# Attention with block masks on eight cores: the copy of two heads' mask rows becomes two copies

## The chip, the cores and the metric

One Trainium2 chip, all eight of its cores, each with its own queries and no exchange between them. The metric is the device time in microseconds (us) of the slowest core, from one launch. The engines are TensorE (PE, with its weight loads as PEld), VectorE (DVE), ScalarE (ACT), GpSimd (POOL) and SyncE (SP), each of which takes its own instructions in order and waits for the others by semaphores.

## What is computed

`out = x + attention(xn) + experts(xn)` with `xn = layernorm(x)`, x of 2048 tokens by 512. Attention has 32 heads of 16 dimensions. The keys are cut into chunks of 64 tokens; each query takes its own chunk and those chunks with the highest products with the chunk's mean key, four in all, and inside them only keys that are not later than itself:

```python
gate = jnp.einsum('bshd,bnhd->bhsn', q, kmean)
gate = jnp.where(future[None, None], NEG, gate)
gate = jnp.where(self_blk[None, None], -NEG, gate)
_, topk_idx = jax.lax.top_k(gate, TOPK)
...
scores = jnp.einsum('bshd,bthd->bhst', q, k) * scale
scores = jnp.where(allowed, scores, NEG)
p = jax.nn.softmax(scores, axis=-1)
o = jnp.einsum('bhst,bthd->bshd', p, v)
```

Then come a root mean square norm of each head's output, a sigmoid gate, the output product with Wo, and a router that picks one of eight rank 64 experts per token.

## The kernel before

Each core holds 256 queries (four chunks of 64) and all 2048 keys. The first half of the kernel (some 150 us) makes the projections, the rotation, the split of q and k into bf16 parts and the experts. The second half is a loop over the 32 heads, written out by hand on every engine, and it is where the change lies.

**Operands.** `qstack` holds for each head 96 rows of query parts (KR = 96) and, in its last 32 partitions, the mask rows: for each query and chunk zero or a large negative number. `kstack` has in the same partitions an indicator of the chunk of each key, so that one product gives the masked score. Row 127 of qstack takes the maximum of a query's scores, so that the exponential is of score minus maximum.

**Two passes over the scores.** `piece(h, n)`, n = 0 to 4 (PE lines 817 and 822), makes masked scores of 127 rows without the maximum; DVE reduces each to its maximum (line 1530) out of two alternating PSUM banks; POOL and DVE (lines 1767 and 1537) bring these maxima into the mask tile `maskq`. PE turns that tile (`max_rows`, line 791) into the PSUM bank MISC. ACT copies it from there into the mask rows of qstack (`max_rows` of ACT, line 1229). Only then can `scores(h, g)`, g = 0 to 2 (lines 840 and 844), make the scores again with the keys in the partitions and the maximum inside. ACT takes `exponential(h, g)` of them (line 1254; 1024, 1024 and 640 columns), and PE multiplies by the values (`values(h, g)`, line 855).

**What one copy serves.** By `rows_of(h)` PE turns the tiles of two heads at once: of head h, whose maximum is now in, and of head h + 2, whose masks have no maximum yet. ACT copies both in one instruction, 32 partitions by 512 columns, and counts `misc_read` up. Four heads (0, 1, 30, 31) have only their own rows, 256 columns. Three of PE's instructions wait for this count: `scores(h, 0)` (line 833, `misc_at("max", h)`), `piece(h + 2, 0)` through `masks_at(h + 2)`, which is the same `misc_at("max", h)` for every head from 4 on (line 810), and, since MISC is one bank, whatever writes MISC next: the next `max_rows` or a `merge` (line 800, the outputs of four heads brought together).

**Order of PE** in round h of the loop: scores(h, 0); piece(h+2, 0); values(h-1, 1); piece(h+2, 1); values(h-1, 2); in some rounds the gate products of four later heads (line 755); scores(h, 1); scores(h, 2); piece(h+2, 2); max_rows(h+1); piece(h+2, 3); values(h, 0); piece(h+2, 4); and in the rounds in which `merge_after(h)` is not None (6, 10, 14, 18, 22, 26, 28, 32) merge.

**Order of ACT** in round h: exponential(h, 0); the two copies of a merge of the round before, if there was one (`merged_rows`, lines 1267 and 1272); `evacuate(h-1)` (line 1262); exponential(h, 1); max_rows(h+1); exponential(h, 2).

So the copy for head h+1 is made in ACT's round h, and PE needs it at the top of its round h+1, twice: for scores(h+1, 0), and directly behind that for piece(h+3, 0). SP loads the parts of kstack four heads ahead, when the scores of a head are done.

Of the kernel before, what the change touches and what calls it, by code (L numbers as in the profile page):

```python
# [9 lines left out]
P = 128  # L10
S = 2048
D = 512
NH = 32
# [11 lines left out]
NQ = S // CORES  # L25
# [4 lines left out]
KR = SLOTS * HD  # L30
# [33 lines left out]
def q_range(j):  # L64

    if j == 0:
        return 0, 128
    if j < 6:
        return 0, 256
    if j < 9:  # L70
        return 0, 192
    if j < 13:
        return 0, 128
    return 64, 128
# [65 lines left out]
def wait(eng, sem, value):  # L140
    if value > 0:
        eng.wait_ge(sem, value)
# [3 lines left out]
def merge_after(h):  # L146


    if h in (NH - HB, NH):
        return h // HB - 1  # L150
    if HB < h < NH - HB and h % HB == 2:
        return h // HB - 1
    return None
# [34 lines left out]
def misc_at(what, i):  # L188
    return MISC_USES.index((what, i))
# [8 lines left out]
def rows_of(h):  # L198

    return (h, h + 2) if h and HB <= h + 2 < NH else (h,)  # L200


def build(nc, x, xt, xq, wqkv, wlr, wg2, wo, wa, wb, onorm, br, rope, ropeq, krows, cbias, fut, perm, identf, identb, tri,
# [8 lines left out]
    with ExitStack() as ctx:  # L212
        def sb(name, shape, dt):
            return ctx.enter_context(nc.sbuf_tensor(name, shape, dt))

        def sem(name):
            return ctx.enter_context(nc.semaphore(name))
# [33 lines left out]
        qstack = sb("qstack", [P, NH, NQ], BF16)  # L251
# [152 lines left out]
        b_init = sem("b_init")  # L404
        misc_done = sem("misc_done")
        misc_read = sem("misc_read")
        tk_step = sem("tk_step")
        mk_step = sem("mk_step")
        mask_ready = sem("mask_ready")
# [50 lines left out]
        def s2_pair(i):  # L460

            b = 2 + 2 * (i % 2)
            return ps[:, b:b + 2, :].rearrange("p b c -> p (b c)")
# [3 lines left out]
        MISCB = MISC.bitcast(BF16)  # L467
# [172 lines left out]
        def _(pe):  # L640
# [184 lines left out]
            def scores(h, g):  # L825

                i = NG * h + g
                wait(pe, exp_done, i - 1)
                if i == 1:

                    pe.wait_ge(e_read, QT)
                if g == 0:
                    pe.wait_ge(misc_read, misc_at("max", h) + 1)
                dst = s2_pair(i)
                for j in PV_ORDER[g]:
                    at, (q0, q1) = TILE_AT[j][1], q_range(j)

                    wide = P if g else 32
                    for r in range(0, P, wide):
                        mm = pe.matmul(dst[r:r + wide, at:at + q1 - q0], kstack[:, h % RING, j * P + r:j * P + r + wide],  # L840
                                       qstack[:, h, q0:q1], start=True, stop=(j > 1), tile_position=(0, r))
                    if j <= 1:
                        for r in range(0, P, wide):
                            mm = pe.matmul(dst[r:r + wide, at + P * j:at + P * j + P], idb[:, r:r + wide], own_sb[:, j, :],  # L844
                                           start=False, stop=True, tile_position=(0, r))
                mm.then_inc(s2_done, 1)
# [200 lines left out]
            for h in range(NH + 1):  # L1047
                if h < NH:
                    scores(h, 0)
# [14 lines left out]
                if h < NH:  # L1064
                    scores(h, 1)
                    scores(h, 2)
# [33 lines left out]
        def _(act):  # L1100
# [123 lines left out]
                nc.scalar.copy(qstack[KR:P, 0:HB, :].rearrange("p h c -> p (h c)"), MISCB[KR:P, :]).then_inc(misc_read, 1)  # L1224

            def max_rows(h):
                act.wait_ge(misc_done, misc_at("max", h) + 1)
                heads = rows_of(h)
                nc.scalar.copy(qstack[KR:P, h:heads[-1] + 1:2, :],  # L1229
                               MISCB[KR:P, 0:NQ * len(heads)].rearrange("p (h c) -> p h c", c=NQ)).then_inc(misc_read, 1)  # L1230

            def hidden(i):

                act.wait_ge(ht_done, i + 1)
                nc.scalar.copy(hm[:, :, i * P:(i + 1) * P], ps[:, 4 + i, :].rearrange("p (k c) -> p k c", k=KT)).then_inc(hm_done, 1)

            def expert_sums(t):
                act.wait_ge(e_done, t + 1)
                nc.scalar.copy(esum[:, t, :], ps[:, 4 + t, :]).then_inc(e_read, 1)
# [4 lines left out]
            hidden(0)  # L1244
            hidden(1)
            max_rows(0)
            for t in range(QT):
                expert_sums(t)

            def exponential(h, g):  # L1250
                i = NG * h + g
                act.wait_ge(s2_done, i + 1)
                wait(act, pv_done, i - PROBS + 1)
                nc.scalar.activation(prob[:, i % PROBS, 0:WIDTH[g]], s2_pair(i)[:, 0:WIDTH[g]], ACT.Exp,  # L1254
                                     scale=float(HD) ** -0.5).then_inc(exp_done, 1)

            def evacuate(h):
                act.wait_ge(pv_done, NG * (h + 1))

                if h >= 2 * HB:  # L1260
                    act.wait_ge(misc_done, misc_at("merge", h // HB - 2) + 1)
                nc.scalar.copy(stage[:, h % (2 * HB), :], PV).then_inc(pv_read, 1)

            def merged_rows(bt):

                act.wait_ge(misc_done, misc_at("merge", bt) + 1)
                nc.scalar.activation(sq_at[bt], MISC[:, 0:NQ], ACT.Square).then_inc(sq_done, 1)
                if bt == NHB - 1:
                    return

                wait(act, u_done, bt - 1)
                nc.scalar.copy(merged[:, bt % 2, :], MISC[:, 0:NQ]).then_inc(misc_read, 1)
# [7 lines left out]
            for h in range(NH + 1):  # L1280
                if h < NH:
                    exponential(h, 0)
                if h and merge_after(h - 1) is not None:
                    merged_rows(merge_after(h - 1))
                if 1 <= h < NH - 2:
                    evacuate(h - 1)
                if h == NH:

                    nc.scalar.activation(scratch, idf[:, 0:1], ACT.Sqrt)
                if h < NH:  # L1290
                    exponential(h, 1)
                if h + 1 < NH:
                    max_rows(h + 1)
                if h < NH:
                    exponential(h, 2)
            merged_rows(NHB - 1)

            last_roots()
# [586 lines left out]
```

## Time and profile before

| what | value |
|---|---|
| time, median of 3 runs | 317.33 us (314.51, 317.33, 319.31) |
| the profiled execution's own time | 313.23 us |
| its span on the slowest core (core 5) | 311.1 us |
| spans of the eight cores | 307.3 to 311.1 us |
| mean granted TensorE clock of the cores | 0.978 to 0.989 |
| copies of line 1229 | 28 of 512 columns, 4 of 256 |

The profile is of one execution on core 5. Times in the rows are microseconds from the start of the span, unless a column says ns. A row of a timeline is a start, a duration, the engine, the line, the operation with its shapes and how many of them are drawn together; in brackets stands how long the engine had been idle before it and who ended that by the profile's reading of semaphores.

### The profile page before, as it was taken

The page shows a single profiled execution, that of the slowest core. Times are in us where ns is not written, and L with a number is a line of the kernel's source. Part 1 is how long each engine was busy: PE and PEld are TensorE (multiplying, and loading weights), DVE is VectorE, ACT ScalarE, POOL GpSimd, SP SyncE. Part 2 cuts the span into 40 slices and gives each one's busy share as a digit, 9 for nine tenths or more (in the row PEclk, how much of TensorE's full clock was granted, in tenths as well). Part 3 has the DMA queues.
Part 4 walks back from the last instruction along what each step waited for, and adds up shares of the span by engine and source line. Part 5 has one row for each costly group of instructions (what it writes and reads, how often), then busy time and mean ns, then how long its engine had stood idle before and what let it go on. Part 6 is the DMA issues. An engine that isn't in the chain of part 4 may idle for free.

```text
span 311.1 us, 9407 instructions; the slowest of 8 cores (307.3 to 311.1 us)
## 1 busy us (share of the span) xinstructions
PE 294.1 (95%) x3868; PEld 212.3 (68%) x3868; DVE 222.2 (71%) x579; ACT 179.6 (58%) x260; POOL 113.8 (37%) x127
## 2 busy tenths in 40 slices
PE   8599899999998958999999999999999999999995
PEld 8276688888866745775366667667666766676674
DVE  0549979958665442565478988989899898876663
ACT  1412536064123235824168888888888888888860
POOL 0001579395477992720003244405040220403140
PEclk9869999999999997999999999999999999999999
DMA  5999990399011865999923324423432332232001
GB/s 133 247 274 262 271 302 8 87 313 330 14 54 49 208 193 94 227 226 194 241 73 103 89 72 103 103 68 92 105 90 74 97 102 79 83 103 55 3 2 67
DMA packets 28778, 41.14 MB, mean 132 GB/s; under 512 B 7600, under 2 KB 18608, under 8 KB 28096
## 3 DMA queue, kind: packets, MB, share of 16 engines
q1 hardware_dynamic: 28736, 40.54, 49.5%
q8 instruction: 31, 0.51, 0.7%
q14 instruction: 11, 0.09, 0.1%
HBM read 32.83 MB, written 7.70 MB: 130 GB/s over the span
## 4 chain that ended last, share of the span: by engine, by line
PE 59%; DVE 2%; POOL 2%; ACT 1%; issue 0%; DVEq 0%; POOLq 0%
PE ps L817 14%; PE ps L840 14%; PE ps L855 12%; PE ps L731 5%; PE ps L955 3%; PE ps L940 2%; PE ps L1042 2%; PE ps L800 2%; PE ps L791 1%; PE ps L844 1%; PE ps L755 1%; POOL arena L487 1%; PE ps L883 1%; POOL arena L1706 1%; PE ps L822 1%; ACT arena L1147 0%
## 5 line engine op out<-in xcount | busy, mean ns | idle before, releaser
L1530 DVE TENSOR_REDUCE arena<-ps 128x1 f32<-128x512 f32 x160 | 104.8, 688 | 24.5 <-PE ps L822 16.8
L1254 ACT ACTIVATE arena<-ps 128x1024 f32<-128x1024 f32 (+1 forms) x96 | 88.0, 918 | 15.1 <-PE ps L840 11.4
L817 PE MATMUL ps<-kstack,qstack 127*32 127x512 bf16 x640 | 73.7, 385 | 0.1
L855 PE MATMUL ps<-arena,vall 128*17 128x256 f32 (+3 forms) x1024 | 62.6, 306 | 0.0
L840 PE MATMUL ps<-qstack,kstack 128*32 128x256 bf16 (+4 forms) x896 | 52.5, 253 | 0.5 <-ACT qstack L1229 0.5
L1767 POOL TENSOR_TENSOR arena<-arena,pick_sb 128x10 f32<-128x10 f32 x32 | 6.5, 204 | 111.1 <-DVE arena L1530 110.6
L840 PEld LDWEIGHTS ps<-qstack,kstack 128*32 128x32 bf16 (+1 forms) x896 | 38.1, 97 | 13.2 <-ACT arena L1254 6.4
L855 PEld LDWEIGHTS ps<-arena,vall 128*17 128x17 f32 x1024 | 35.8, 97 | 5.9 <-issue 0.2
L817 PEld LDWEIGHTS ps<-kstack,qstack 127*32 127x32 bf16 x640 | 24.4, 94 | 21.0 <-DVE arena L1530 17.5
L1142 ACT CAST arena<-arena 128x1024 bf16<-128x1024 f32 (+1 forms) x10 | 9.6, 959 | 40.1 <-POOL arena L1706 40.1
L731 PE MATMUL ps<-wh,xh 128*128 128x512 f32 x64 | 26.6, 415 | 1.4 <-POOL wl L1688 0.8
L731 PE MATMUL ps<-wl,xh 128*128 128x512 f32 x64 | 25.7, 401 | 0.0
L731 PE MATMUL ps<-wh,xl 128*128 128x512 f32 x64 | 25.5, 398 | 0.0
L822 PE MATMUL ps<-tri_sb,idb 128*32 128x64 bf16 x256 | 25.4, 193 | 0.0
L703 PE MATMUL ps<-xh,wh 128*128 128x512 f32 x56 | 22.6, 404 | 1.0 <-DVE kstack L1403 1.0
L703 PE MATMUL ps<-xh,wl 128*128 128x512 f32 x56 | 21.8, 390 | 0.0
L703 PE MATMUL ps<-xl,wh 128*128 128x512 f32 x56 | 21.8, 390 | 0.0
L1409 DVE TENSOR_REDUCE ksum<-arena 128x16 f32<-128x1024 f32 x8 | 9.8, 1220 | 15.4 <-POOL arena L1706 15.4
L1229 ACT COPY qstack<-ps 32x512 bf16<-32x512 bf16 (+1 forms) x32 | 17.6, 552 | 5.4 <-PE ps L791 4.7
L477 POOL TENSOR_TENSOR arena<-arena 128x1024 bf16<-128x1024 f32 (+1 forms) x9 | 19.1, 2118 | 2.7 <-ACT arena L1147 2.3
L487 POOL TENSOR_TENSOR arena<-arena 128x1024 f32<-128x1024 f32 (+1 forms) x9 | 18.4, 2042 | 1.9 <-ACT arena L1142 1.4
L1705 POOL TENSOR_TENSOR arena<-kstack 128x512 f32<-128x512 f32 (+1 forms) x10 | 11.8, 1176 | 16.7 <-DVE kstack L1403 16.7
(183 smaller groups left out, 514.5 us busy)
## 6 DMA issues: line engine op xcount, KB each, us to landing
k_parts<-arena SPq DMA_DIRECT2D x16, 384.0 KB, 4.7
kstack<-k_parts SPq DMA_DIRECT2D x32, 192.0 KB, 3.3
kstack<-k_parts SPq DMA_DIRECT2D x32, 128.0 KB, 3.1
qstack<-x SPq DMA_DIRECT2D x3, 1024.0 KB, 11.6
arena<-rope SPq DMA_DIRECT2D x4, 512.0 KB, 12.0
qstack<-xt SPq DMA_DIRECT2D x2, 1024.0 KB, 10.0
kstack<-k_parts SPq DMA_DIRECT2D x32, 64.0 KB, 3.0
qstack<-q_parts SPq DMA_DIRECT2D x12, 128.0 KB, 4.4
```

The costliest lines, as they stand in the source:

```text
L477: ops.tensor_tensor(parts[:, v % 4, :, 2, 0:wd], rot[:, v % 4, :, 0:wd], parts[:, v % 4, :, 1, 0:wd], ALU.subtract).then_inc(lo_done, 1)
L487: ops.tensor_tensor(rot[:, v % 4, :, 0:wd], rot[:, v % 4, :, 0:wd], parts[:, v % 4, :, 0, 0:wd], ALU.subtract).then_inc(res_done, 1)
L703: mm = pe.matmul(pbank(u, half), a[:, 0, k, m * P:(m + 1) * P], b[:, n % 2, k, :], start=(k == 0 and a is wh and b is xh), stop=(k == KT - ...
L731: mm = pe.matmul(ps[:, V_BANKS[t % len(V_BANKS)], :], a[:, n % 2, k, at:at + P], b[:, 1, k, :], start=(k == 0 and a is xh and b is wh), st ...
L817: mm = pe.matmul(o, qstack[0:P - 1, h, q0:q0 + 32], kstack[0:P - 1, h % RING, key:key + BW], start=True, stop=(r > 0), tile_position=(0, at))
L822: mm = pe.matmul(o[:, 0:CH], idb[:, at:at + 32], tri_sb[:], start=False, stop=True, tile_position=(0, at))
L840: mm = pe.matmul(dst[r:r + wide, at:at + q1 - q0], kstack[:, h % RING, j * P + r:j * P + r + wide], qstack[:, h, q0:q1], start=True, stop= ...
L855: mm = pe.matmul(PV[32 * r:32 * r + VW, q0:q1], v4[:, h, j, :], prob[:, i % PROBS, at:at + q1 - q0], start=(j in PV_FIRST), stop=(j in PV_ ...
L1229: nc.scalar.copy(qstack[KR:P, h:heads[-1] + 1:2, :], MISCB[KR:P, 0:NQ * len(heads)].rearrange("p (h c) -> p h c", c=NQ)).then_inc(misc_rea ...
L1254: nc.scalar.activation(prob[:, i % PROBS, 0:WIDTH[g]], s2_pair(i)[:, 0:WIDTH[g]], ACT.Exp, scale=float(HD) ** -0.5).then_inc(exp_done, 1)
L1530: nc.vector.tensor_reduce(mxp[:, h % 2, n:n + 1], S1[i % 2], AX.X, ALU.max).then_inc(s1_read, 1)
L1705: nc.gpsimd.tensor_tensor(rot[:, u % 4, 0, 0:wd], pr[:, 0], pr[:, 1], ALU.subtract)
```

## The change

A new semaphore `own_rows`. ACT's `max_rows(h)` copies only head h's own 256 columns and counts `own_rows`; `scores(h, 0)` waits for that instead of `misc_read`. A new ACT step `mask_rows(h)` copies the other 256 columns, those of head h + 2, where there are any, and counts `misc_read` (without a second head it only counts). It stands behind the third exponential of the round; in rounds with a merge it stands in front of it, directly behind the first copy. The waits of piece, max_rows and merge for `misc_read` are as they were.

```diff
+        own_rows = sem("own_rows")
...
                 if g == 0:
-                    pe.wait_ge(misc_read, misc_at("max", h) + 1)
+                    pe.wait_ge(own_rows, h + 1)
...
             def max_rows(h):
                 act.wait_ge(misc_done, misc_at("max", h) + 1)
+                nc.scalar.copy(qstack[KR:P, h, :], MISCB[KR:P, 0:NQ]).then_inc(own_rows, 1)
+
+            def mask_rows(h):
+                act.wait_ge(own_rows, h + 1)
                 heads = rows_of(h)
-                nc.scalar.copy(qstack[KR:P, h:heads[-1] + 1:2, :],
-                               MISCB[KR:P, 0:NQ * len(heads)].rearrange("p (h c) -> p h c", c=NQ)).then_inc(misc_read, 1)
+                if len(heads) > 1:
+                    nc.scalar.copy(qstack[KR:P, heads[1], :], MISCB[KR:P, NQ:2 * NQ]).then_inc(misc_read, 1)
+                else:
+                    act.sem_inc(misc_read, 1)
...
             max_rows(0)
+            mask_rows(0)
...
                 if h + 1 < NH:
                     max_rows(h + 1)
+                if h + 1 < NH and merge_after(h) is not None:
+                    mask_rows(h + 1)
                 if h < NH:
                     exponential(h, 2)
+                if h + 1 < NH and merge_after(h) is None:
+                    mask_rows(h + 1)
```

## Rows read from the trace of the kernel before

**Rows 1.** Page: busy time of PE, granted clock in 40 slices, chain by line

```profile
PE 294.1 (95%) x3868; PEld 212.3 (68%) x3868; DVE 222.2 (71%) x579; ACT 179.6 (58%) x260; POOL 113.8 (37%) x127
...
PEclk9869999999999997999999999999999999999999
...
PE ps L817 14%; PE ps L840 14%; PE ps L855 12%; PE ps L731 5%; PE ps L955 3%; PE ps L940 2%; PE ps L1042 2%; PE ps L800 2%; PE ps L791 1%; PE ps L844 1%; PE ps L755 1%; POOL arena L487 1%; PE ps L883 1%; POOL arena L1706 1%; PE ps L822 1%; ACT arena L1147 0%
```

**Rows 2.** Busy time by windows: four heads of the loop, 209 to 227 us

```profile
209.00:227.00 18.00, 18.00 (x412) 12.52 (x404) 15.88 (x51) 15.22 (x23) 4.49 (x9) 1.00 0.34 92
```

**Rows 3.** Groups of ACT by line and shape, 150 to 300 us

```profile
L1254 ACT ACTIVATE arena<-ps 128x640 f32<-128x640 f32 x32 | 22.5, 704 | 0.8
L1229 ACT COPY qstack<-ps 32x512 bf16<-32x512 bf16 x28 | 16.2, 578 | 0.7
...
L1229 ACT COPY qstack<-ps 32x256 bf16<-32x256 bf16 x4 | 1.5, 365 | 4.8 <-PE ps L791 4.7
```

**Rows 4.** Timeline of ACT, 204 to 223 us, a merge at its start

```profile
204.25 0.58 ACT L1229 COPY qstack<-ps 32x512 bf16<-32x512 bf16 x1
204.85 0.70 ACT L1254 ACTIVATE arena<-ps 128x640 f32<-128x640 f32 x1
206.15 1.02 ACT L1254 ACTIVATE arena<-ps 128x1024 f32<-128x1024 f32 x1 [0.59 <-PE ps L840]
207.07 0.38 ACT L1267 ACTIVATE arena<-ps 128x256 f32<-128x256 f32 x1
207.33 0.38 ACT L1272 COPY arena<-ps 128x256 f32<-128x256 f32 x1
...
209.05 0.58 ACT L1229 COPY qstack<-ps 32x512 bf16<-32x512 bf16 x1
...
213.40 0.58 ACT L1229 COPY qstack<-ps 32x512 bf16<-32x512 bf16 x1
...
216.89 1.02 ACT L1254 ACTIVATE arena<-ps 128x1024 f32<-128x1024 f32 x1 [0.37 <-PE ps L840]
217.94 0.58 ACT L1229 COPY qstack<-ps 32x512 bf16<-32x512 bf16 x1
218.54 1.87 ACT L1254 ACTIVATE arena<-ps 128x640 f32<-128x640 f32 x2
...
222.29 0.58 ACT L1229 COPY qstack<-ps 32x512 bf16<-32x512 bf16 x1
```

**Rows 5.** Timeline of PE's weight loads, 218.2 to 220.7 us

```profile
218.28 0.10 PEld L817 LDWEIGHTS ps<-kstack,qstack 127*32 127x32 bf16 x4 [0.43 <-DVE arena L1530]
218.63 0.13 PEld L840 LDWEIGHTS ps<-qstack,kstack 128*32 128x32 bf16 x4 [0.25 <-issue]
...
219.05 0.12 PEld L817 LDWEIGHTS ps<-kstack,qstack 127*32 127x32 bf16 x4
...
220.53 0.11 PEld L840 LDWEIGHTS ps<-qstack,kstack 128*128 128x128 bf16 x2 [0.21 <-ACT arena L1254]
```

**Rows 6.** Timeline of PE's matmuls in the same stretch

```profile
218.28 0.40 PE L817 MATMUL ps<-kstack,qstack 127*32 127x512 bf16 x4
218.66 0.29 PE L840 MATMUL ps<-qstack,kstack 128*32 128x256 bf16 x4
...
219.15 0.40 PE L817 MATMUL ps<-kstack,qstack 127*32 127x512 bf16 x4
219.37 0.21 PE L822 MATMUL ps<-tri_sb,idb 128*32 128x64 bf16 x4
```

**Rows 7.** Timeline of PE's weight loads, 204.2 to 205.2 us: a merge

```profile
204.94 0.19 PEld L800 LDWEIGHTS ps<-arena 128*32 128x32 f32 x8 [0.25 <-issue]
```

**Rows 8.** Timeline of DVE, 217.5 to 224.2 us

```profile
219.71 1.41 DVE L1530 TENSOR_REDUCE arena<-ps 128x1 f32<-128x512 f32 x2 [0.28 <-POOL arena L1767]
...
221.88 1.89 DVE L1530 TENSOR_REDUCE arena<-ps 128x1 f32<-128x512 f32 x3 [0.31 <-PE ps L822]
```

**Rows 9.** Windows: PE ahead of the loop, with granted clock

```profile
120.00:122.00 2.00, 2.00 (x6) 1.52 (x6) 0.83 (x2) 0.18 (x1) 0.00 (x0) 0.50 0.53 128
```

## The prediction

> **What bounds the kernel now.** I began with the page. TensorE is busy for 95% of the span, its granted clock stands at or near full in the slices of the loop over heads, and the chain that ended last is almost wholly PE's: lines 817, 840 and 855 with 14, 14 and 12% of the span [rows 1]. The reader is to see that ACT, with its 58%, is in that chain with nothing worth a name. But a busy PE in this profile is not a PE at its peak, so I went to the loop itself. In the windows of four heads (18.0 us) PE counts as busy throughout, DVE for 15.9, ACT for 15.2, at clock 1.00 [rows 2]. The timeline of ACT gives the beat: the copy of line 1229 starts at 204.25, 209.05, 213.40, 217.94 and 222.29, so heads take 4.80 (with a merge), 4.35, 4.54 (with gate products) and 4.35 us [rows 4]. I call the start of that copy C.
>
> Then I asked what PE waits for at the head of a round. The copy runs from 217.94 to 218.52, and PE's first weight load of scores(h, 0) comes at 218.63, 0.11 behind the copy's end, after 0.25 us of idle [rows 5]. The view names no releaser ("issue"), but line 833's wait for the copy is the only one that ends there; in the merge round it is the same, copy to 204.83, load of line 800 at 204.94 [rows 4, 7]. All 28 long copies show this. So the copy really is on the path. By how much? Piece 4 streams 512 columns from 218.28; the next matmul behind such a piece comes 0.22 later (219.15 to 219.37), so scores could start at 218.50 and start at 218.66 [rows 6]. The wait costs 0.16 us a head.
>
> The second fact is the one that decides. Piece(h+2, 0) follows scores(h, 0) with a weight load at 219.05 and a matmul at 219.15, that is C + 1.11 and C + 1.21 [rows 5, 6]. It waits for misc_read, which today is counted at C + 0.58, so that wait is free.
>
> **The change part by part.**
>
> *The shorter first copy.* 256 columns take 0.365 us, 512 take 0.578 [rows 3]. own_rows is counted at C + 0.37 and PE could load the scores from C + 0.48, in time for the end of piece 4 at C + 0.56. Taken alone it gives back the whole 0.16 us of a head, and the four single copies give nothing, as they are as long as before. The bounds for this edit are 0 and 28 x 0.16 = 4.5 us gained.
>
> *The third exponential* starts 0.21 us earlier. It takes 0.704 [rows 3], and nobody waits for it at once: values(h, 2) comes more than a microsecond later. I cost it at nothing.
>
> *The second copy and the wait behind it.* In a round without merge ACT now does: copy 0.365, 0.02 (the distance that stands today between this copy and the exponential, 218.52 to 218.54 [rows 4]), exponential 0.704, 0.02, copy 0.365. That ends at C + 1.47 instead of C + 0.58. With the 0.11 us from copy's end to weight load [rows 5], piece(h+2, 0) can begin at C + 1.58. At an idle PE the matmul starts with its load (both at 218.28 for piece 4 [rows 5, 6]), so its matmul goes from C + 1.21 to C + 1.58: 0.37 us later, although the scores ahead of it are done 0.16 us sooner. PE stands still for some half a microsecond in between. Bounds from both sides: the load itself moves from 1.11 to 1.58, 0.47 us, if nothing of the queueing comes back; 0.27 us if the second copy overlaps the exponential by 0.10, as the square at 207.07 overlaps the exponential that ends at 207.17 [rows 4]. I take 0.37, from the rows of line 1229 itself.
>
> Who is queued behind that wait? PE takes its stream in order, so values(h-1, 1), piece 1, values(h-1, 2) and then scores(h, 1) all come 0.37 later. Nothing in between has slack to give: from the piece's load at 219.05 PE issues with hardly a gap until scores(h, 1) at 220.53 [rows 5]. From scores(h, 1) hangs exponential(h, 1), behind which stands the next copy (216.89 + 1.02 = 217.91, copy at 217.94 [rows 4]): so C itself moves and the delay repeats every head. DVE is no cover: its first reduction (219.71) starts behind that very piece, its third (221.88) waits for PE's line 822 [rows 8]; in the rounds in which it runs without a gap it runs from the delayed reduction on, and so is late as well.
>
> *ACT as the next bound.* Exponential(h+1, 0) now comes behind the second copy, at C + 1.49, where today it starts at C + 1.45 (218.54 + 1.87 - 1.02 = 219.39 [rows 4]). It ends at C + 2.5, before scores(h, 2), its first user, would run. ACT adds 0.15 us to some 3.8 of a period of 4.5 [rows 2, 3]. Nothing.
>
> *Merge rounds.* There both copies stand ahead of the exponential: 0.365 + 0.02 + 0.365 = 0.75 instead of 0.578, and merge waits for the second, so +0.17 us; if two copies overlap by 0.12, as 207.07 + 0.38 against 207.33 does [rows 4], +0.03. Between these ends I take 0.10. Piece(h+2, 0) comes after merge and finds its rows ready.
>
> A rule is to be weighed at this place. Line 1229 keeps 0.02 us from its neighbours on both sides in all 28 long copies, while the square and the copies of a merge overlap by 0.10 to 0.12 [rows 4]. The Trainium skill says that back-to-back ACTIVATEs overlap by about 93 ns ("ScalarE: Activation LUTs", section "What ACT_TABLE_LOAD costs"). By that rule the copy behind the exponential would come sooner, and the sum would be that of the second rival below; by the rows of line 1229 it is the sum that follows.
>
> **The sum.** Copies with a second head are those of heads 2 to 29, 28 of them [rows 3]; seven stand in merge rounds (for heads 7, 11, 15, 19, 23, 27, 29), 21 do not. 21 x 0.37 + 7 x 0.10 = 7.8 + 0.7 = 8.5 us. The profiled execution took 313.2 us (span 311.1 and 2.1 around it), so 321.7 for one like it. The median of the runs shown is 317.3, 1.3% above the profiled one; on that footing it is 325.8 us, 2.7% more, and this I predict.
>
> **Rivals.**
>
> 1. *The wait removed is what counts.* If the mask rows were there when PE reaches piece(h+2, 0), the 0.16 us of a head would be kept in the 21 rounds without merge: 3.4 us less, 313.9 us. For it: the copy's end is today the releaser of every round. The point from which it decides: misc_read would have to be counted by C + 1.0, and an exponential of 0.704 stands between; both durations would have to be wrong by half a microsecond.
>
> 2. *Copies overlap their neighbours* by 0.10: 21 x 0.27 + 7 x 0.03 = 5.9 us more, 323.2 us, 1.9%. For it: squares and copies of 128 partitions. Against it: not one of the copies of line 1229.
>
> 3. *Part is given back.* The lost 0.37 is made good in half of the heads, by room in PE's pairs of weight loads that the busy time hides, or because DVE's unbroken rounds set the beat there: 4.3 us more, 321.6 us. Against it: the regular beat and the ungapped issue.
>
> 4. *The clock falls in the new pauses.* Ahead of the loop, after PE had stood idle for 3.4 and then 1.4 us, the granted clock was 0.50, the lower of its two levels, 1.2 GHz, and six matmuls took the 2 us [rows 9]. If a quarter of the loop's 144 us ran so, it would lose 18 us: 344 us. Against it: in today's loop, with pauses of 0.2 to 0.4 us every head, the clock stays at 1.00 [rows 2, 5], and the new one is about 0.5.
>
> **How the numbers follow.** Forecast 0.72, rival 1 0.05, rival 2 0.12, rival 3 0.07, rival 4 0.04. The forecast's own bounds are 5.9 (0.27 a head) and 21 x 0.47 + 7 x 0.17 = 11.1 us: 323.2 to 328.4 us. The runs shown spread from 2.8 below to 2.0 above their median, so I widen to 320.5 to 330.5, which takes in rivals 2 and 3. Two per cent, about what a measurement of this kernel can tell from no change, is 6.3 us. Slower by more: the forecast but for its lowest edge, half of rival 2, and rival 4, together 0.83. Within: rival 3, the rest of rival 2, most of rival 1, 0.15. Faster: 0.02.
>
> **What would show it.** Line 1229 splits into copies of 0.365 us; in rounds without merge the second stands 0.02 behind the 640 column exponential. PE's load of scores comes some 0.56 us behind C, and the load of piece 0 at C + 1.58 with about half a microsecond of idle in front, ended by ACT's second copy. The beat is 4.72 us where it was 4.35, and 4.9 where it was 4.80. It is wrong if piece 0 does not wait, if the copies overlap, or if the beat stays below 4.6 though the wait is there: then rival 3 holds and the cover must be found.

## The result and the profile after

The changed kernel took 328.16 us in the median of 4 runs (325.94 to 329.88) where the kernel before took 316.39 (314.51 to 319.31). The ratio is 1.038, 95% interval 1.026 to 1.051: slower, as forecast, and a little more than the 325.8 us of the forecast. Ratios and their intervals use undisturbed runs alone, here three of each kernel: those in which neither half of the chip (cores 0 to 3, 4 to 7) ran over 1% longer than the other at a lower clock, and which lie within 1.5% of their kernel's fastest. In two later comparisons the ratio was 1.037 (1.023 to 1.052, and 1.029 to 1.045).

The changed kernel has its lines shifted: 1230 is the first copy, 1237 the second, 1264 the exponential, 811 the waits in front of piece(h, 0), 818 and 823 its matmuls, 841 those of scores, 856 those of values, 801 merge, 1545 DVE's reduction. The page of its slowest core, core 3: busy times of PE, and the chain by line.

```profile
PE 296.0 (91%) x3868; PEld 212.0 (65%) x3868; DVE 222.1 (68%) x579; ACT 183.5 (56%) x288; POOL 113.3 (35%) x127
...
DVE arena L1545 13%; PE ps L818 8%; PE ps L856 7%; PE ps L841 7%; PE ps L732 3%; PE ps L956 3%; POOL arena L488 2%; ACT arena L1264 2%; DMA m_parts<-kmp 2%; DMA qstack<-q_parts 2%; PE ps L941 2%; PE ps L1043 2%; PE ps L801 2%; DVE arena L1535 1%; POOL arena L1721 1%
```

The matmuls are the same in number and nearly in time, but PE's share fell from 95 to 91%. The chain, which was almost all PE's [rows 1], now names DVE with 13%. That name misleads, as the next rows show. Here is ACT's timeline of the changed kernel: a round with a merge, one without, and the start of the next.

```profile
251.57 0.36 ACT L1230 COPY qstack<-ps 32x256 bf16<-32x256 bf16 x1
251.97 0.36 ACT L1237 COPY qstack<-ps 32x256 bf16<-32x256 bf16 x1
252.36 0.70 ACT L1264 ACTIVATE arena<-ps 128x640 f32<-128x640 f32 x1
...
256.56 0.36 ACT L1230 COPY qstack<-ps 32x256 bf16<-32x256 bf16 x1
256.94 0.70 ACT L1264 ACTIVATE arena<-ps 128x640 f32<-128x640 f32 x1
257.67 0.36 ACT L1237 COPY qstack<-ps 32x256 bf16<-32x256 bf16 x1
258.06 1.02 ACT L1264 ACTIVATE arena<-ps 128x1024 f32<-128x1024 f32 x1
...
261.27 0.36 ACT L1230 COPY qstack<-ps 32x256 bf16<-32x256 bf16 x1
261.66 0.70 ACT L1264 ACTIVATE arena<-ps 128x640 f32<-128x640 f32 x1
262.38 0.36 ACT L1237 COPY qstack<-ps 32x256 bf16<-32x256 bf16 x1
```

From first copy to first copy pass 4.99 us with a merge (4.98 in the mean of the seven, 4.80 in rows 4) and 4.71 without (4.35). With C the start of the first copy, the second ends at C + 1.48 (262.38 + 0.365 against 261.27). What waits for it is in the timeline of PE's weight loads, in the same round.

```profile
261.60 0.10 PEld L818 LDWEIGHTS ps<-kstack,qstack 127*32 127x32 bf16 x4 [0.43 <-DVE arena L1545]
261.74 0.13 PEld L841 LDWEIGHTS ps<-qstack,kstack 128*32 128x32 bf16 x4
...
262.82 0.13 PEld L818 LDWEIGHTS ps<-kstack,qstack 127*32 127x32 bf16 x4 [0.60 <-DVE arena L1545]
```

The 0.25 us in front of the scores [rows 5] are gone: their load comes at C + 0.47. In their place stand 0.60 us in front of piece 0, whose load comes at C + 1.55, 0.07 behind the second copy. The profile puts this wait down to DVE, because the load also carries a wait for a reduction, and one happened to end at 262.75. But by the program piece 0 needs the reduction of the last piece but one, for the bank that it writes, and the one that ended at 262.75 is that of the last piece. The wait for ACT's count is an instruction of PE's sequencer, shown at line 810 before and 811 after. The view gives the count, then the shortest, median and longest duration in ns. First before, then after.

```profile
L810 PEldq EVENT_SEMAPHORE  x32: 51/51/51, 140.3 to 286.4; - x32
```

```profile
L811 PEldq EVENT_SEMAPHORE  x32: 51/834/930, 145.9 to 300.8; - x32
```

This instruction waits for two things, ACT's count and the landing of the kstack parts by DMA. In each of the 21 rounds without merge it ended 0.04 us behind the second copy, wherever it had begun, so it is the copy that it waited for. Experiments 1 and 4 test that.

DVE starts late for the same reason. Its timeline in the changed kernel:

```profile
263.40 1.41 DVE L1545 TENSOR_REDUCE arena<-ps 128x1 f32<-128x512 f32 x2 [0.65 <-PE ps L823]
```

It was idle for 0.28 us at this place before [rows 8]. From the start of the first 640 column exponential to that of the last, which I call the loop below, the kernel before takes 138.11 us and the changed one 147.05, on each of the eight cores within 0.05. So 8.9 of the 11.8 us lie in the loop. The end behind it is 12.8 to 13.0 us in both. The rest lies ahead of the loop.

### The profile page after: what moved, and what is told of

It reads as the page before. It is cut to its first block, busy times and chain, and to the rows that moved or that the text cites. A ratio compares the mean times of both kernels' runs of the same rounds, so it can differ in the third digit from the quotient of the medians.

```text
span 325.6 us, 9439 instructions; the slowest of 8 cores (316.9 to 325.6 us)
## 1 busy us (share of the span) xinstructions
PE 296.0 (91%) x3868; PEld 212.0 (65%) x3868; DVE 222.1 (68%) x579; ACT 183.5 (56%) x288; POOL 113.3 (35%) x127
## 4 chain that ended last, share of the span: by engine, by line
PE 36%; DVE 16%; POOL 6%; issue 5%; DMA 4%; ACT 4%; SPq 2%; DVEq 0%; POOLq 0%
DVE arena L1545 13%; PE ps L818 8%; PE ps L856 7%; PE ps L841 7%; PE ps L732 3%; PE ps L956 3%; POOL arena L488 2%; ACT arena L1264 2%; DMA m_parts<-kmp 2%; DMA qstack<-q_parts 2%; PE ps L941 2%; PE ps L1043 2%; PE ps L801 2%; DVE arena L1535 1%; POOL arena L1721 1%
## 5 line engine op out<-in xcount | busy, mean ns | idle before, releaser
L732 PE MATMUL ps<-wh,xh 128*128 128x512 f32 x64 | 27.5, 430 | 3.4 <-DVE arena L1357 3.3
L732 PE MATMUL ps<-wl,xh 128*128 128x512 f32 x64 | 27.1, 423 | 0.0
L732 PE MATMUL ps<-wh,xl 128*128 128x512 f32 x64 | 27.0, 422 | 0.0
L1135 ACT ACTIVATE vall<-ps,arena 128x512 f32<-128x512 f32 x16 | 11.4, 712 | 16.0 <-PE ps L732 14.9
L1272 ACT COPY arena<-ps 128x256 f32<-128x256 f32 x29 | 11.0, 381 | 12.7 <-PE ps L856 12.7
```

Source lines behind the costliest of these rows:

```text
L732: mm = pe.matmul(ps[:, V_BANKS[t % len(V_BANKS)], :], a[:, n % 2, k, at:at + P], b[:, 1, k, :], start=(k == 0 and a is xh and b is wh), st ...
L1135: nc.scalar.activation(v4[:, :, t, 0:HD], ps[:, V_BANKS[t % len(V_BANKS)], :].rearrange("p (h d) -> p h d", h=NH), ACT.Copy, scale=rstd[:, ...
```

## The experiments

All times of the loop below are from the profile of each run; they repeat within 0.2 us over cores and runs, while whole runs vary by some us. Experiments 3, 4, 6 and 8 have one run each, and of them only the loop is used. "Kernel 1" is the kernel of experiment 1, and so on.

**1. Both copies ahead of the third exponential, always.**

```diff
-                if h + 1 < NH and merge_after(h) is not None:
+                if h + 1 < NH:
                     mask_rows(h + 1)
                 if h < NH:
                     exponential(h, 2)
-                if h + 1 < NH and merge_after(h) is None:
-                    mask_rows(h + 1)
```

> The second copy always stands directly behind the first, ahead of the third exponential. The loop over heads (start of the first 640 column exponential to the start of the last) took 138.11 us before and 147.05 in the changed kernel. Theory (the place behind the exponential is the whole loss, TensorE sets the beat): piece 0 no longer waits, the scores keep their 0.16 us, merge rounds stay 0.19 longer: 21 x -0.16 + 7 x 0.19 = -2.0, loop 136.1 us, rounds without merge 4.19. Rival (the ring of DVE reductions, piece 4, scores, piece 0 caps the beat in the rounds with match_replace and gate products): those rounds stay at 4.35 and 4.54, only one in four gains 0.16, loop about 138. Second rival (the second copy costs wherever it stands, by ACT's load): loop 140 or more.

Loop 136.07 us; ratio 0.995 (0.991 to 0.999). Timelines of ACT and of PE's loads in this kernel:

```profile
216.14 0.36 ACT L1230 COPY qstack<-ps 32x256 bf16<-32x256 bf16 x1
216.54 0.36 ACT L1237 COPY qstack<-ps 32x256 bf16<-32x256 bf16 x1
216.93 0.70 ACT L1264 ACTIVATE arena<-ps 128x640 f32<-128x640 f32 x1
```

```profile
216.62 0.13 PEld L841 LDWEIGHTS ps<-qstack,kstack 128*32 128x32 bf16 x4
...
217.09 0.11 PEld L818 LDWEIGHTS ps<-kstack,qstack 127*32 127x32 bf16 x4
```

The scores' load keeps its C + 0.48 and piece 0 follows at C + 0.95 without a pause. It has to wait for the kstack parts and for DVE as in the changed kernel, so neither of these made the stall. The same instructions in another place turn a loss of 8.9 us into a gain of 2.0, so the place of the second copy is the loss: 11.0 us of loop. The rival of DVE's ring falls too: that DVE's reductions, piece 4, the scores and the next piece 0, each waiting for the one before, would hold some rounds at 4.35 and 4.54. Rounds take 4.18 to 4.22, and 4.38 with gate products; in one of the latter DVE runs five reductions without a gap where it had paused for POOL:

```profile
211.35 3.42 DVE L1543 TENSOR_REDUCE arena<-ps 128x1 f32<-128x512 f32 x5
```

**2. One copy in the merge rounds, two elsewhere.**

```diff
+                    if together(h):
+                        pe.wait_ge(misc_read, misc_at("max", h) + 1)
+                    else:
+                        pe.wait_ge(own_rows, own_at(h))
...
                 act.wait_ge(misc_done, misc_at("max", h) + 1)
+                if together(h):
...
+                    return
                 nc.scalar.copy(qstack[KR:P, h, :], MISCB[KR:P, 0:NQ]).then_inc(own_rows, 1)
```

`together(h)` is true where `merge_after(h - 1)` is not None. There the old copy of both heads stands, and everywhere else the second copy stands as in kernel 1.

> As both_ahead, but in the seven merge rounds the old single copy of 512 columns with the old wait. Theory (TensorE sets the beat): 21 x -0.16 = -3.4, loop 134.7 us against 138.11 before, merge rounds 4.80. Rival (DVE's ring caps most rounds): loop 136.8 to 137.8. Against both_ahead the seven merge rounds alone should differ, by 0.18 us each, 1.3 us in all, if nothing takes it up.

Loop 134.78 us, ratio 0.987 (0.981 to 0.993). The split alone is worth 3.3 us, 0.16 in the mean of 21 rounds, and costs 1.3 in the seven merge rounds when it is made there.

**3. PE given other work while it waits.** The changed kernel with two steps exchanged.

```diff
-                if h + 2 < NH:
-                    piece(h + 2, 0)
                 if h >= 1:
                     values(h - 1, 1)
+                if h + 2 < NH:
+                    piece(h + 2, 0)
```

> The changed kernel with one step of TensorE moved: piece(h+2, 0) behind values(h-1, 1), so that TensorE has 0.43 us of other work while the second copy is awaited. Theory one (what is lost is TensorE's standing time alone): the stall shrinks to below 0.1 us, rounds without merge fall from 4.71 to about 4.25 to 4.35, loop about 138. Theory two (piece 0 is late for DVE as before, and the delay runs through the reductions, piece 4 and the next scores): rounds with match_replace stay above 4.6, those with little on DVE recover, loop 142 to 146.

Loop 144.12 us: theory two, but not in every round. The starts of four first copies show three kinds of round, of 4.64, 5.14 and 4.29 us.

```profile
212.38 0.36 ACT L1230 COPY qstack<-ps 32x256 bf16<-32x256 bf16 x1
...
217.02 0.36 ACT L1230 COPY qstack<-ps 32x256 bf16<-32x256 bf16 x1
...
222.16 0.36 ACT L1230 COPY qstack<-ps 32x256 bf16<-32x256 bf16 x1
...
226.45 0.36 ACT L1230 COPY qstack<-ps 32x256 bf16<-32x256 bf16 x1
```

Nine of the 21 rounds take 4.29, less than the 4.35 of the kernel before: there the loss is gone once PE has other work. The five behind a merge, in which DVE has match_replace to do between its reductions, take 4.64 (4.71 in the changed kernel), and two more 4.48 and 4.54. The five with gate products became slower than in the changed kernel, 5.14 against 4.91. In one of these PE has no stall in front of piece 0 any more, its timeline of loads goes

```profile
217.65 0.10 PEld L818 LDWEIGHTS ps<-kstack,qstack 127*32 127x32 bf16 x4 [0.66 <-DVE arena L1545]
...
218.26 0.32 PEld L856 LDWEIGHTS ps<-arena,vall 128*17 128x17 f32 x10
218.59 0.10 PEld L818 LDWEIGHTS ps<-kstack,qstack 127*32 127x32 bf16 x1
```

yet DVE still waits 0.66 us for piece 0:

```profile
219.46 1.29 DVE L1545 TENSOR_REDUCE arena<-ps 128x1 f32<-128x512 f32 x2 [0.66 <-PE ps L823]
```

and PE now waits for DVE in front of piece 4, the 0.66 us at 217.65 where it waited 0.43 before [rows 5]. In such rounds piece 0 is needed early by DVE, and is not only in PE's way. Over the whole loop 2.9 us come back: 3.8 in the nine rounds and 0.8 in seven others, less 1.2 in the rounds with gate products and 0.5 in the first round of the loop, which had lost nothing before.

**4. One more copy behind the exponential.**

```diff
                 if len(heads) > 1:
+                    if merge_after(h - 1) is None:
+                        nc.scalar.copy(spare[KR:P, :], MISCB[KR:P, NQ:2 * NQ])
                     nc.scalar.copy(qstack[KR:P, heads[1], :], MISCB[KR:P, NQ:2 * NQ]).then_inc(misc_read, 1)
```

`spare` is a new tile that nothing reads.

> The changed kernel with a further copy of the same 256 columns into a spare tile ahead of the second copy, in the 21 rounds without merge. Theory (all that stands ahead of misc_read on ACT is on the path): the beat goes from 4.71 to 5.05 to 5.10 with each further copy costing its 0.365 to 0.39 us, loop 147.05 + 21 x 0.37 = 154.8 us. If copies overlap by 0.10: 152.7. Rival (something else has slack in the round): less than 0.2 a round, loop under 151.

Loop 152.70 us, 0.27 more in each of 21 rounds. The two copies start 0.28 apart:

```profile
217.74 0.36 ACT L1231 COPY qstack<-ps 32x256 bf16<-32x256 bf16 x1
218.13 0.70 ACT L1267 ACTIVATE arena<-ps 128x640 f32<-128x640 f32 x1
218.86 0.37 ACT L1239 COPY spare<-ps 32x256 bf16<-32x256 bf16 x1
219.14 0.36 ACT L1240 COPY qstack<-ps 32x256 bf16<-32x256 bf16 x1
```

The further copy puts the counting one off by 0.27 us, and the round pays that in full. And the releaser is shown, by DVE's and PE's timelines in this run:

```profile
217.39 1.88 DVE L1548 TENSOR_REDUCE arena<-ps 128x1 f32<-128x512 f32 x3
```

```profile
219.56 0.13 PEld L819 LDWEIGHTS ps<-kstack,qstack 127*32 127x32 bf16 x4 [0.83 <-DVE arena L1548]
```

DVE was done at 219.27, the copy at 219.50, and the load came at 219.56, though the profile still names DVE.

**5. The changed kernel again.**

> The changed kernel once more, for the 3 us by which its times lay above the 8.9 us that its loop is longer. Theory (they come from the stretch ahead of the loop, which the change does not touch and which ended at 156.3 to 160.1 us on the cores before and at 157.0 to 165.7 in the changed kernel): loop again 147.0 on all cores, stretch ahead of it near 158.5 in the mean, ratio near 1.028. Rival (the change lengthens that stretch): the mean stays near 161 and the ratio near 1.038.

Loop 147.06 us again. The stretch ahead of it was 160.1 us in the mean of the cores and 165.5 on the slowest, against an expected 158.5 in the mean; the ratio stayed at 1.037 (1.023 to 1.052). See experiment 9.

**6. The second copy without the wait for its own engine's count.** From kernel 1, without `act.wait_ge(own_rows, h + 1)` ahead of the second copy.

> As both_ahead, but the second copy no longer waits for the count of the first, which its engine made itself (the two write different columns of the tile; where there is no second head the count still waits). Theory (that wait, not the 32 partitions, keeps the copies apart): second copy 0.10 to 0.12 sooner, merge rounds 0.10 to 0.12 shorter, loop 136.07 - 7 x 0.11 = 135.3 us. Rival (copies of 32 partitions keep their distance whatever they wait for): loop 136.1.

Loop 135.17 us, 0.13 less in each merge round. ACT's timeline:

```profile
208.38 0.36 ACT L1230 COPY qstack<-ps 32x256 bf16<-32x256 bf16 x1
208.66 0.36 ACT L1236 COPY qstack<-ps 32x256 bf16<-32x256 bf16 x1
```

They start 0.28 apart where the wait kept them at 0.40. The wait of an engine for its own count is what held the copies apart.

**7. Merge behind the next scores.** From kernel 6, in PE's order.

```diff
                 if h < NH:
                     scores(h, 0)
+                if h and h < NH and merge_after(h - 1) is not None:
+                    merge(merge_after(h - 1))
...
-                if merge_after(h) is not None:
+                if h == NH:
                     merge(merge_after(h))
```

> As no_own_wait, with TensorE's merge moved from the end of its round to behind the next scores(h, 0), where its rows are long there. Theory (each round keeps 0.16 us of scores, merge rounds too): 138.11 - 28 x 0.16 = 133.6 us, with the cap seen in the match_replace rounds 133.8. Rival (the wait returns elsewhere, the merged rows come later to ACT and hold up its queue): 134.8 or more.

Loop 133.50 us, rounds with a merge 4.61. PE's loads in a merge round follow with a pause of no more than 0.10 us:

```profile
222.26 0.27 PEld L841 LDWEIGHTS ps<-qstack,kstack 128*32 128x32 bf16 x12
222.53 0.23 PEld L801 LDWEIGHTS ps<-arena 128*32 128x32 f32 x8
222.86 0.10 PEld L818 LDWEIGHTS ps<-kstack,qstack 127*32 127x32 bf16 x4
```

Ratio 0.987 (0.977 to 0.997).

**8. The changed kernel without the early scores.** The scores wait for the second copy again.

```diff
-                    pe.wait_ge(own_rows, h + 1)
+                    pe.wait_ge(misc_read, misc_at("max", h) + 1)
```

> The changed kernel with scores(h, 0) waiting for misc_read again, so that only the split and the place of the second copy are left of the change. Theory (ready scores fill part of the wait for the second copy): scores start at C + 1.55 and piece 0 follows 0.49 later at C + 2.04, 0.83 later than before: rounds without merge 5.18, loop 147.05 + 21 x 0.47 = 156.9 us. In merge rounds little changes. Rival (early scores are worth their 0.16 alone): loop 150.4 us.

Loop 158.41 us, 5.25 a round: more than expected, 0.54 above the changed kernel instead of 0.47. PE's loads:

```profile
218.37 0.13 PEld L841 LDWEIGHTS ps<-qstack,kstack 128*32 128x32 bf16 x4 [1.12 <-ACT arena L1264]
...
218.78 0.12 PEld L818 LDWEIGHTS ps<-kstack,qstack 127*32 127x32 bf16 x4
```

The early scores are worth 0.16 us where nothing follows to be waited for and 0.54 where they fill the wait for the second copy. The two halves of the change don't add: the late copy without the early scores costs 0.90 a round (5.25 against 4.35), and the early scores hide more than half of it.

**9. More rounds of the changed kernel and of the best one.**

> The changed kernel in more rounds. The slowest core left the stretch ahead of the loop at 161.3 to 167.8 us in its seven undisturbed runs so far and at 159.4 to 164.8 in the sixteen of the kernel before, by the spans less the loop (147.05 or 138.11) and the rest of 12.87 us. Theory (chance: the same instructions run there): the two come together, ratio 1.027 to 1.030. Rival (the changed program is slower there too): the gap of 2 to 3 us stays and the ratio is 1.035 or more.

> The best version in more rounds, to narrow an interval of 0.977 to 0.997. Its loop is 4.6 us shorter than before (133.5 against 138.11). Theory (nothing but the loop differs): ratio 0.985 to 0.986. Rival (the stretch ahead of the loop moves as well): below 0.980 or above 0.990.

The changed kernel: loop 147.06, ratio 1.037 (1.029 to 1.045). Kernel 7: loop 133.47, ratio 0.986 (0.980 to 0.991), 309.8 us in the median. Its loop is 4.6 us shorter than that of the kernel before.

For the stretch ahead of the loop I took each undisturbed run's longest span less its kernel's loop and 12.87 us: 163.8 us in the mean of 12 runs of the changed kernel, 161.6 in 22 of the kernel before, 161.5 in 9 of kernel 1 and 161.8 in 12 of kernel 7. The standard deviation within one kernel is 1.2 to 2.1. By this count a gap of some 2 us stayed, against the theory of chance. But the count is uneven: it leaves out eight runs of the kernel before with a last core at 165.4 to 166.6 us, though all their cores had a mean clock of 0.97 or more, and it keeps three of the changed kernel that were as late. Over all runs whose cores had 0.965 or more the means are 164.0 (13 runs) and 162.7 (30 runs): a gap of 1.2 us with a standard error of 0.7. Later than 164 us came 6 of the 13 and 12 of the 30. So a difference between the kernels in this stretch is not shown, nor is it ruled out. Kernel 1 issues the same instructions ahead of the loop as the changed one, and its ten runs give 161.9, so an added instruction is not the cause.

What makes a core late is in the traces. In the twelve profiles six cores entered the loop later than 162 us, five of the changed kernel and one of kernel 4. In all six TensorE had stood still for 2.0 to 4.0 us in front of the first gate products, until a DMA of query parts had landed. Core 4 in experiment 5:

```profile
132.38 0.36 PE L756 MATMUL ps<-mstack,qstack 96*128 96x32 bf16 x8 [3.96 <-DMA qstack<-q_parts]
```

The clock was lower after it. Windows of that core (the busy times are of PE, PEld, DVE, ACT and POOL, then comes the granted clock), then of core 5 in the kernel before:

```profile
128.00:132.00 4.00, 0.41 (x2) 0.00 (x0) 3.05 (x5) 2.57 (x4) 4.00 (x3) 1.00 1.15 150
132.00:136.00 4.00, 3.62 (x18) 2.92 (x19) 2.98 (x27) 0.00 (x0) 0.20 (x1) 0.68 1.05 229
```

```profile
128.00:132.00 4.00, 4.00 (x26) 3.17 (x25) 3.86 (x9) 3.09 (x5) 4.00 (x3) 1.00 1.02 281
132.00:136.00 4.00, 4.00 (x25) 3.15 (x25) 3.79 (x36) 1.24 (x2) 0.59 (x1) 1.00 1.04 282
```

Why that DMA lands late in some cores and not in others was not found. It stays open.

## Why the prediction came out as it did

- *What bounds the kernel.* Right. The first copy released the scores in every round, and taking that away is worth the 0.16 us a round that the rows gave (experiment 2: 3.3 us in 21 rounds, 3.4 by the sum). The load of the scores came at C + 0.47 and not at the C + 0.56 named as a sign; it was their first matmul that came at C + 0.56.
- *The wait of piece 0.* Right in place and price. Expected were the second copy's end at C + 1.47, piece 0's load and matmul at C + 1.58, and 0.37 us a round. Measured were C + 1.48, a load at C + 1.55, a matmul at C + 1.58, and 0.36. The load came 0.07 behind the copy where I had taken the 0.11 of the scores' load, and the matmul 0.03 behind its load where I had taken none. These two small misses cancel, which is luck. Experiments 1 and 4 show the cause from both sides.
- *No slack behind it.* Right: the full 0.36 stayed in every round. The reason named first, PE's stream, is the whole of it in nine of the 21 rounds, which recover when PE's pause is filled (experiment 3). In the others the late reductions of DVE hold the round up as well, which the prediction had only as "no cover" and "late as well".
- *Merge rounds.* The term was mis-sized. I took 0.10, halfway between copies with and without overlap; the copies kept 0.03 apart and the rounds grew by 0.18, just above the upper end. What the prediction did not see is that the second copy's wait for `own_rows`, which the change itself brought in, keeps it from overlapping the first: without it the merge rounds take 4.85 instead of 4.98 (experiment 6). The seven rounds came to 1.3 us instead of 0.7 and the 21 others to 7.6 instead of 7.8, so the loop grew by 8.9 instead of 8.5 us.
- *ACT not the next bound.* Right: it is busy for 56% of the span. In the round from 256.56 on its first large exponential starts at C + 1.50, where C + 1.49 was expected, and that did not hold up the round.
- *The rule of overlap.* The Trainium skill ("ScalarE: Activation LUTs", "What ACT_TABLE_LOAD costs") has back-to-back ACTIVATEs overlap by about 93 ns. The traces agree for two exponentials, which overlap by 0.10 in kernel 1 (0.70 and 1.02 us in 1.62), and two copies of 32 partitions do so by 0.09 us as soon as the second doesn't wait for the first one's count (experiments 4 and 6). Between the exponential and a copy of 32 partitions no run shows an overlap, and where they follow directly the distance stayed at 0.02 to 0.03. Rival 2 falls.
- *The clock.* In the loop's windows the granted clock stayed at 1.00, pauses of 0.60 us a round and all. Rival 4 falls for the loop.

```profile
208.00:227.00 19.00, 17.83 (x402) 12.23 (x398) 15.64 (x50) 15.55 (x27) 4.49 (x9) 1.00 0.35 86
```

- *The whole time.* The sum had nothing for the stretch ahead of the loop, since the change does not touch it. The measured difference is 11.8 us where 8.5 were forecast; 0.4 of the 3.3 us between them is the loop's, and the rest is the open point of experiment 9. The time itself is only 2.4 us above the forecast, since the kernel before came out 0.9 us below the 317.3 from which the forecast starts.

## What to carry to other kernels

When one copy serves two readers, ask for each reader when it needs its half; the second reader's deadline decides where the second half may go, and here it stood half a microsecond behind the first's. A piece of work that is moved behind another delays everything that is queued behind its reader, on every engine that waits in turn for that reader. Giving the waiting engine other work brings the loss back only in rounds in which no other engine needed the delayed work early. The profile's name of a releaser can be a bystander that ended at the same moment: look at the sequencer's own wait, and lengthen the suspect to see whether the load moves with it.

## What the runs showed of the hardware

An engine's wait for a count that its own previous instruction gives costs it the overlap with that instruction: 0.12 us between two copies of 0.365 (starts 0.40 apart with it, 0.28 without). The two copies here write different columns of qstack, and the second reads nothing that the first wrote, so the program did not need the wait.

PE's EVENT_SEMAPHORE lasts as long as the wait does: 51 ns where all was there, 834 ns in the median where it was not, ending 0.04 us behind the copy that released it.
